# Three chunks of 5, 6 and 5 sequences, six y buffers and three residual slots in a routed FFN - attention - FFN kernel

## The diff under test

The 16 sequences of each FFN are cut into three chunks of 5, 6 and 5 in place of four of 3, 5, 5 and 3. By the formula of `stages()` they need 56, 64 and 56 tiles; the four need 40, 56, 56 and 40. The ring of residual slots `xb` has three places instead of four (4 KB a partition each), that of `ybuf` six instead of four (2 KB each). The 16 zero blocks of a chunk are issued as four pieces of four, which the scheduler places one by one, instead of as one piece; the weights in its tables are set to a quarter. All order on the engines is worked out anew.

```diff
--- before.py
+++ after.py
@@ -39,15 +39,15 @@
 
 SLOT = 256
 ROW = 2 * D
-CHUNKS = (3, 5, 5, 3)
+CHUNKS = (5, 6, 5)
 NC = len(CHUNKS)
-RING_X = 4
+RING_X = 3
 RING_W = 8
 RING_S = 3
 RING_F = 1
 LATE, FILL = 1.5, 1.2
 RING_P = 3
-RING_Y = 4
+RING_Y = 6
 GATES, DOWNS, SIDES = 2, 1, 4
 ROUTE_STEPS = 27
 ROUTED_AT, BASE_AT, IDX_AT = 16, 18, 21
@@ -75,7 +75,7 @@
 
 
     WEIGHT = dict(
-        SP=dict(wload=0.5, load=0.5, store=0.5, zero_rows=1.0, tails=24.0, xload=2.6, ystore=0.5),
+        SP=dict(wload=0.5, load=0.5, store=0.5, zero_rows=1.0, tails=6.0, xload=2.6, ystore=0.5),
         PE=dict(turn_w=0.9, small=0.4, turnR=1.2, logits=0.9, rank=0.4, turn_tab=0.5, gate=1.6, up=1.6, down=0.85,
                 turnA=1.2, proj=3.0, second=4.0, gproj=1.6, kv=2.5, z=0.6, apply=2.2, regroup=1.2, out=6.0),
         ACT=dict(small_hi=0.6, w_hi=0.6, w_copy=0.6, norm=2.1, normA=2.1, xs_hi=1.05, xtf_hi=1.03, xtf_lo=1.03, sigmoid=0.9,
@@ -85,7 +85,7 @@
                  slots=1.5, weights=2.2, table_cols=3.7, table=0.3, prod=0.7, h_lo=0.7, shared_sum=0.7, combine=3.3,
                  statsA=1.85, xta_lo=1.4, add_bias=1.4, gate_bias=0.7, finish=1.25,
                  kv_mask=0.45, mix=3.0, gate_out=1.45, residual=1.4))
-    MOVES = dict(wload=0.8, load=1.6, store=1.6, zero_rows=14.0, tails=24.0, xload=2.9, ystore=0.85, scatter=1.7, gather=1.7)
+    MOVES = dict(wload=0.8, load=1.6, store=1.6, zero_rows=14.0, tails=6.0, xload=2.9, ystore=0.85, scatter=1.7, gather=1.7)
     RANK = dict(down=0, silu=0, yev=0, prod=0, rootR=0, rootA=0)
     EARLY = ("stats", "norm", "xs_hi", "xs_lo", "turnR", "xtf_hi", "xtf_lo", "logits", "sigmoid", "scores", "groups",
              "experts", "rank", "slots", "weights")
@@ -188,7 +188,8 @@
             piece("table_cols", q, ("weights", last))
             piece("turn_tab", q, ("table_cols", q))
             piece("table", q, ("turn_tab", q))
-            piece("tails", q, ("table_cols", q), ("zero_rows", 0))
+            for e in range(0, E, 4):
+                piece("tails", (q, e), ("table_cols", q), ("zero_rows", 0), *[("next", "tails", (q, e - 4))] * (e > 0))
         for p in range(RING_P):
             self.xload_piece(p)
         for n in range(SEQS):
@@ -269,7 +270,7 @@
     def xload_piece(self, p):
         q = self.stage_of_tile(2 * p)
         last = self.stage[q]["routings"][-1]
-        self.piece("xload", p, ("table", q), ("tails", q), ("scatter", (last, TT - 1)), ("zero_rows", q % NC),
+        self.piece("xload", p, ("table", q), ("tails", (q, E - 4)), ("scatter", (last, TT - 1)), ("zero_rows", q % NC),
                    *[("next", "xload", p - 1)] * (p > 0))
 
     def unit_pieces(self, g, unit):
@@ -810,17 +811,18 @@
                 sp.dma_start(spare.rearrange("(p b j) c -> p b (j c)", b=E, j=2),
                              block_of_zeros.unsqueeze(1).broadcast_to([P, E, 2 * ROW])).then_inc(spare_zeroed[i], 16)
 
-            def tails(q):
-
-                sp.wait_ge(ends_done, q + 1)
-                if q == 0:
-                    sp.wait_ge(zeros_stored, 16)
-                for e in range(0, E, 4):
-                    _, rows4 = nc.values_load_multi_w_load_instructions(
-                        ends[0:1, q, e:e + 4], engines=[mybir.EngineType.SP], min_val=0, max_val=E * stage[q]["region"] - SLOT,
-                        skip_runtime_bounds_check_because="an expert's rows end within its region, a tile before the next one's")
-                    for row in rows4:
-                        sp.dma_start(xd[q % NC][bass.ds(row, SLOT), :], zeros[:, :]).then_inc(tails_filled, 16)
+            def tails(key):
+
+                q, e = key
+                if e == 0:
+                    sp.wait_ge(ends_done, q + 1)
+                    if q == 0:
+                        sp.wait_ge(zeros_stored, 16)
+                _, rows4 = nc.values_load_multi_w_load_instructions(
+                    ends[0:1, q, e:e + 4], engines=[mybir.EngineType.SP], min_val=0, max_val=E * stage[q]["region"] - SLOT,
+                    skip_runtime_bounds_check_because="an expert's rows end within its region, a tile before the next one's")
+                for row in rows4:
+                    sp.dma_start(xd[q % NC][bass.ds(row, SLOT), :], zeros[:, :]).then_inc(tails_filled, 16)
 
             row_of = {}
 
```

## What the kernel has to compute

```python
# x: 16 sequences x 512 tokens x 256, float32
def ffn(h):                                   # 16 experts, 4 of them for each token
    s = sigmoid(h @ router.T); sc = s + e_bias
    # 4 groups of 4 experts; a group's score is the sum of its best two; best 2 groups kept
    tidx = top4(sc within the kept groups)
    tw = s[tidx] / (sum(s[tidx]) + 1e-20) * 2.5
    yo = einsum('tei,ehi->teh', silu(h @ gate_w.T) * (h @ up_w.T), down_w)   # inner width 128
    return sum over the 4 experts of tw * yo  +  shared_mlp(h)               # shared width 256

def attn(h):                                  # 16 heads of 16, linear attention
    q = softplus(gelu(h @ q_w1.T + b) @ q_w2.T + b);  k = the same with its own weights
    v = gelu(h @ v_w.T + b);  g = gelu(h @ g_w.T + b)
    z = 1 / (scale * q . sum(k) + 256)
    return (((q k^T) v * scale + v) * z * g) @ p_w.T + p_b

x = x + 0.5 * ffn(layernorm(x))
x = x + attn(layernorm(x))
x = x + 0.5 * ffn(layernorm(x))
```

## Where the time went without the edit

| | before |
|---|---|
| median of 3 runs | 2264.4 us (2260.81 to 2275.32) |
| the profiled execution's own time | 2263.11 us |
| span in the profile | 2261.4 us |
| TensorE matmul busy | 1702.6 us, 75% |
| VectorE busy | 1207.4 us, 53% |
| ScalarE busy | 1101.3 us, 49% |
| GpSimd busy | 1124.4 us, 50% |
| mean granted clock | 0.892 |
| DMA moved | 448.61 MB, mean 198 GB/s |

### One profiled run, no edit

How to read it: one execution, slowest core, us unless ns; L and a number is a source line. 1 busy time by engine, 2 the same in 40 slices (tenths; PEclk the granted TensorE clock), 3 DMA queues, 4 the chain that set the end, 5 groups by cost and what they waited for, 6 DMA issues and landing times.

```text
span 2261.4 us, 41585 instructions
## 1 busy us (share of the span) xinstructions
PE 1702.6 (75%) x12699; PEld 1277.2 (56%) x12699; DVE 1207.4 (53%) x3475; ACT 1101.3 (49%) x1751; POOL 1124.4 (50%) x1249
## 2 busy tenths in 40 slices
PE   6568788758987589898788888878787876777630
PEld 4345565536766466766566667656565755555520
DVE  6768666535554454556456645545664543431433
ACT  6335444236764267566556665555565532233320
POOL 2776775771225740636355426236356325712676
PEclk9789998879999889999899999889999998888975
DMA  9977998976349973657458656447587799999973
GB/s 322 378 224 196 284 242 247 279 199 136 108 105 240 256 187 99 173 138 168 117 162 214 170 139 184 117 115 187 149 231 192 166 249 233 271 225 225 250 245 114
DMA packets 634971, 448.61 MB, mean 198 GB/s; under 512 B 432759, under 2 KB 591630, under 8 KB 632718
## 3 DMA queue, kind: packets, MB, share of 16 engines
q1 hardware_dynamic: 585426, 311.65, 55.0%
q0 software_dynamic: 49152, 134.28, 19.9%
q10 hardware_dynamic: 188, 0.03, 0.0%
HBM read 135.16 MB, written 243.53 MB: 167 GB/s over the span
## 4 chain that ended last, share of the span: by engine, by line
POOL 26%; PE 24%; issue 15%; DVE 11%; SPq 10%; ACT 8%; DMA 7%; POOLq 0%; DVEq 0%; ACTq 0%
POOL yg L1349 12%; POOL xd L1335 12%; SPq L842 5%; PE bank L861 4%; PE bank L862 4%; PE bank L863 4%; PE bank L1046 3%; DVE xb L1561 2%; DMA yg<-yd,idx 2%; ACT soft L1238 1%; SPq L837 1%; PE bank L1003 1%; ACT L1200 1%; SPq L848 1%; DMA xtp<-xd 1%
## 5 line engine op out<-in xcount | busy, mean ns | idle before, releaser
L1335 POOL DMA_INDIRECT xd<-xs,idx x512 | 522.1, 1020 | 642.7 <-DVE idx L1483 452.6
L1349 POOL DMA_INDIRECT yg<-yd,idx x512 | 517.6, 1011 | 328.6 <-issue 147.8
L861 PE MATMUL bank<-xtp,gu_hi 128*128 128x256 f16 x1536 | 448.6, 292 | 149.8 <-DVE sp_g L1532 76.8
L862 PE MATMUL bank<-xtp,gu_hi 128*128 128x256 f16 x1536 | 447.7, 291 | 0.0
L863 PE MATMUL bank<-xtp,gu_lo 128*128 128x256 f16 x1536 | 447.0, 291 | 0.0
L1207 ACT ACTIVATE ybuf<-bank 128x512 f32<-128x512 f32 x384 | 228.4, 595 | 393.2 <-PE bank L1005 275.3
L1532 DVE SCALAR_TENSOR_TENSOR sp_g<-bank,sp_g 128x512 f32<-128x512 f32 x256 | 176.5, 690 | 295.6 <-PE bank L863 160.3
L1003 PE MATMUL bank<-dn_hi,h_hi 128*128 x768 | 219.5, 286 | 148.9 <-ACT ybuf L1207 126.4
L1561 DVE SCALAR_TENSOR_TENSOR xb<-yg,comb,xb 128x256 f32<-128x256 f32 x512 | 208.4, 477 | 195.7 <-DMA yg<-yd,idx 195.7
L1537 DVE TENSOR_TENSOR h_lo<-sp_g,h_hi 128x512 f16<-128x512 f32 x256 | 175.6, 689 | 199.4 <-ACT h_hi L1194 194.3
L861 PEld LDWEIGHTS bank<-xtp,gu_hi 128*128 x1536 | 159.3, 104 | 214.2 <-issue 185.3
(11 more groups left out here) (199 smaller groups left out, 3140.2 us busy)
## 6 DMA issues: line engine op xcount, KB each, us to landing
yd<-ybuf SPq DMA_DIRECT2D x384, 256.0 KB
xd<-zeros SPq DMA_DIRECT2D x128, 256.0 KB
xd<-yg SPq DMA_DIRECT2D x4, 4096.0 KB, 17.7
xr<-xb SPq DMA_DIRECT2D x32, 512.0 KB, 4.2
xb<-xr SPq DMA_DIRECT2D x32, 512.0 KB, 6.1
xb<-in_attn_x_dram SPq DMA_DIRECT2D x16, 512.0 KB, 5.8
xd<-xs,idx POOLq DMA_INDIRECT x512
yg<-yd,idx POOLq DMA_INDIRECT x512
```

Source lines behind the costliest of these rows:

```text
L861: pe.matmul(out_ap, a_hi, b_hi, start=(i == 0), stop=False)
L862: pe.matmul(out_ap, a_hi, b_lo, start=False, stop=False)
L1335: pool.indirect_dma_start(out=xd[q % NC][:, :], out_offset=bass.IndirectOffsetOnAxis(ap=idx[:, r % SEQS, t, k:k + 1], axis=0), in_=xs[:, r ...
L1349: pool.indirect_dma_start(out=yg[:, half, t % 2, j].bitcast(U32), out_offset=None, in_=yd[q % NC][:, :], in_offset=bass.IndirectOffsetOnAx ...
```

## Expected

Bounds by stage: routing and scatters, TensorE beside attention, pairs under full DMA and y-buffer waits, then gathers and sums. 2264 - 107 - 10 + 25 + 25 + 15 = 2212 us; predicted 2210, 2150 to 2262 in 8 cases of 10.

## On the chip

Run time went down by 2.6%.

The changed kernel takes 2205.9 us (median of 10 runs, 2197.6 to 2218.0) against 2264.2 us (2259.3 to 2277.7): ratio 0.9736, 95% interval 0.9709 to 0.9762. The profiled execution's own time is 2208.9 us, its span 2207.2 us. Matmul busy time fell from 1702.6 to 1628.3 us, and the moved bytes from 448.61 to 419.13 MB; GpSimd's busy time stayed (1122.5 us).

A forecast was written before the change was run, and what follows sets the result against it.

The forecast's parts named there:

- The price of a pair: Stage after the last attention: 16 of 192 padded pairs fall away, each worth 6.7 us, 107 us less.
- Six y buffers and fewer zero blocks: Waits for y stores, 114.7 us: tail fills fall from 128 to 96, two more buffers; 10 us less, an estimate.
- A later start of attention: Start: first pair waits for five routings, attention for 28 pairs instead of 20; mostly absorbed, 25 us charged.
- The longer end: Gathers and sums after the last pair: at least 80 gathers instead of 70; 15 to 45 us, 25 charged.
- Three residual slots: Overlap of routing and attention: three slots leave it less room, 15 us charged.
- strongest rival: Scatter stage starved, sequence loads blocked: 6 us per attention sequence, 45 at the end, about 2310 us; slower by over 1%: 0.08.

## Afterwards

### Why the time fell by 58 us, and where the prediction was right and wrong

**The main cause is padding.** Tiles are counted for the worst split of the tokens in each chunk, so three chunks need 176 tiles for an FFN and four need 192: 16 of 192 pairs fall away over both FFNs. Cutting just these 16 pairs from the kernel with four chunks took it from 2264.5 to 2180.1 us (-84), and putting them back into the changed kernel took it from 2205.9 to 2283.5 us (+78), which is slower than before the change. Everything else in the change together costs 19 to 26 us (2283.5 against 2264.5 with 192 tiles, 2205.9 against 2180.1 with 176). In steps, by medians: four chunks without the 16 pairs 2180.1, three chunks 2185.3 (+5), with three residual slots and six y buffers 2188.6 (+3), with the zero blocks in fours 2205.9 (+17). The last two kernels ran beside other runs of the kernel before; by ratios to those the steps are +8, +3 and +14 us. Only the last is near the edge of what the intervals tell apart, the two before it are inside them.

**The price of a pair was set too high.** The forecast took 6.7 us for each of the 16, 107 us, from the stage after attention, where pairs alone run under a DMA share near 1. The price there is about right: over the whole stage it is 6.9 us before and 6.9 to 7.4 us in the other traces. The step that failed is that all 16 come out of that stage. With the 16 pairs alone removed, 11 came out of it (406 us for 59 pairs became 335 us for 48). The other five came out of the start and the attention phase, for 23 us together, and the end grew by 11 us: 81 gathers were left after the last pair instead of 69. Net 83 us in the spans, 5.2 us a pair.

**Six y buffers and fewer zero blocks, 10 us credited.** Evictions did wait 61 us less for y stores (114.7 to 53.3 us), but with four y buffers put back the changed kernel took 2212.0 us, 6 us more and within the noise, so the 10 us are neither shown nor excluded. Most of that wait was not on the path, and a part changed its place: with six y buffers pairs wait longer for their input. In the changed kernel it is 87.3 us, and 36.8 us with four y buffers back; in the kernel with three chunks alone it is 38.3 us, and 83.7 us once three slots and six y buffers are added, while the wait for y stores falls from 123.1 to 33.4 us.

**A later start of attention, 25 us charged.** It started 69 us later. That was no loss of 69 us, since 44 pairs were done by then instead of 31.5; at the 6.9 us of a pair after attention the 12.5 pairs ahead are worth 86 us, an estimate. The forecast said that the start has room for most of this and charged the rest. The fair comparison is the kernel with four chunks and the same 176 tiles against three chunks alone: attention starts 71 us later (495 to 566 us) and the end is 16 us longer (116 to 132 us), and yet the time is 5 us longer by the medians, inside the intervals. So of the 50 us charged for a later start and a longer end together, about 5 are left.

**What the forecast did not see: a stop.** With four chunks the sequence after the first three could not enter attention until the second chunk was done, and attention stood for 163 us. Three residual slots and six y buffers alone, in the kernel with four chunks, made attention start 29 us later, took the stop away and brought 38 us (2226.6 us), with TensorE busy for 165 us instead of 144 between 640 and 830 us. Which of the two rings did it, and how much of the 38 us is the y buffers', was not separated. The three chunks have no stop with either set of rings, which fits with the rings bringing nothing beside them (2188.6 against 2185.3 us). The stop is no main cause of this result: the kernel with four chunks and 176 tiles still had it, 160 us long, and was faster than the changed one.

**The longer end, 25 us charged within 15 to 45.** As a length of that stage it was right: from the last pair to the end it went from 104 to 140 us, since 99 gathers were left instead of 69, 80 of them of the five sequences of the last chunk. Of the 36 us, 11 came already with the 16 pairs cut in the kernel with four chunks, 16 with three chunks and 8 with the rings. The waits of the changed kernel from 2070 us to the end, and its last gather and last sum:

```profile
DVE xb L1563 <- DMA yg<-yd,idx: 87.7, 13, 8.4
POOL yg L1351 <- issue: 29.9, 98, 0.3
...
2197.73 0.95 POOL L1351 DMA_INDIRECT yg<-yd,idx  x1 [0.30 <-issue]
2200.59 3.25 DVE L1563 SCALAR_TENSOR_TENSOR xb<-yg,comb,xb 128x256 f32<-128x256 f32 x8 [7.00 <-DMA yg<-yd,idx]
```

VectorE's sums wait for landings and GpSimd issues almost without a stop, a gather every 1.3 us, of which 1.0 is its busy time; from the end of the last gather to the end of the kernel there are 8.5 us more. The Trainium skill, page "Perfetto Trace Analysis", section "DMA Instruction — SWDGE (GPSIMD)", says that the end of such an instruction in the profile is the end of descriptor generation, not of the data movement. The trace agrees: the last gather ends at 2198.7 us, and the sum that waits for its data starts at 2200.6 us, 1.9 us later.

**Three residual slots, 15 us charged.** Not seen. Three slots and six y buffers together moved the kernel with three chunks by 3 us, inside the intervals; the slot was not run alone, so a small price, paid back by the y buffers, is not excluded. The forecast's strongest rival, that three slots starve the routing and hold up each of the 16 attention sequences by 6 us, to about 2310 us, would have shown in that run and did not.

**The zero blocks in fours were not priced at all.** They look free, with the same 16 transfers a chunk; they cost most likely some 14 to 17 us (2205.9 us against 2188.6 with the blocks as one piece). The order came out otherwise: in the first chunk residual loads and stores were placed between the blocks, TensorE took the transposes of a later sequence before the first pair, and the first pair ran at 203.3 us instead of 175.1; attention started 13 us later. Which of these costs the time stays open.

The cause and the way were right, but that the total, 2210 us forecast and 2206 measured, is so close is luck. Against the forecast's terms the steps measured 84 us for the pairs instead of 107, about 5 for the start and the end beside that instead of 50, 3 for the slot and the y buffers together instead of 5, and 17 for the zero blocks, which had no price: 2264 - 84 + 5 + 3 + 17 = 2205 us. An overpriced gain and overpriced costs cancelled.

### What to carry to other kernels

Where tile counts are fixed for the worst case, count the padded tiles first: each chunk boundary that goes away here saved 8 pairs, and a run that changes only the count prices them at once. Price a unit of removed work by stage and not by the dearest one, and expect the last stage to give a part back, because work that ran beside the pairs is left over at the end (81 gathers instead of 69 here). Measure the parts of a bundled change alone: here the chunks alone were 20 us faster than the bundle, and splitting one piece of the schedule into four, with the same transfers, gave a new order on every engine that cost most likely 14 to 17 us.

### What the runs showed beyond this

- Three residual slots instead of four, with two more y buffers, made the kernel with four chunks 38 us faster and the kernel with three chunks no faster. In the first case the static scheduler filled the start with pairs instead of starting attention early and stopping it; which of the two rings turned it is not shown.
- The stage after attention takes 6.9 to 7.3 us a pair in seven of the eight kernels (7.4 in the changed kernel with four y buffers), at a DMA share of 0.97 to 1.02 wherever it was read: two more y buffers do not raise its rate.
